# Experts' chunks: rows turned by TensorE instead of by a transposing DMA

### What is the reference?

```python
vals, idx = jax.lax.top_k(probs, K)                                   # K = 2, E = 8
h = jax.nn.relu(jnp.einsum('bsd,edo->ebso', x, w1) + b1[:, None, None, :])
h = jax.nn.relu(jnp.einsum('ebso,eop->ebsp', h, w2) + b2[:, None, None, :])
y = jax.nn.relu(jnp.einsum('ebso,eop->ebsp', h, w3) + b3[:, None, None, :])
onehot = jax.nn.one_hot(idx, E, dtype=x.dtype)
w_tok = jnp.einsum('bske,bsk->bse', onehot, vals)
ind = onehot.max(axis=2)
v = jnp.einsum('ebso,bse->eo', y, w_tok)
out = jnp.einsum('bse,eo->bso', ind, v)
```

### Which lines change?

The rows of a chunk are loaded by SyncE as they lie, into `xr`. TensorE turns them with 16 f16 transposes of 128x128 into two PSUM banks, and one ScalarE copy takes them to `xt`, which has two buffers in place of four. This is done one chunk ahead: TensorE turns chunk s+1 before layer 1 of chunk s, and ScalarE copies it at the head of its round. The accumulators have three pairs of PSUM banks in place of four. Weights, biases, packing and broadcast are issued by GpSimd in the order that they had on SyncE; the rows no longer wait for `dve_y` but for the transposes of the chunk four earlier.

```diff
--- before.py
+++ after.py
@@ -1314,7 +1314,10 @@
         w = sb("w", [P, BUF, 3, 2, KT, C], F16)
         bias = sb("bias", [P, BUF, 3, KT])
         wb = sb("wb", [P, BUF, CH])
-        xt = sb("xt", [P, BUF, 2 * KT, CH], F16)
+        xr = sb("xr", [P, BUF, TPC, C], I32)
+        xt = sb("xt", [P, 2, 2 * KT, CH], F16)
+        id16 = sb("id16", [P, P], F16)
+        id_ready, turned, xt_ready = sem("id_ready"), sem("turned"), sem("xt_ready")
         hf = [sb(f"hf{l}", [P, KT, CH]) for l in range(2)]
         hh = [sb(f"hh{l}", [P, 2, KT, CH], F16) for l in range(2)]
         hl = [sb(f"hl{l}", [P, 2, KT, CH], F16) for l in range(2)]
@@ -1335,46 +1338,70 @@
                                                          sem("o_ready"), sem("x_done"))
 
         SEQ = [(l, s - l) for s in range(NCK + 2) for l in range(3) if 0 <= s - l < NCK]
-        PAIR = {key: n % 4 for n, key in enumerate(SEQ)}
+        PAIR = {key: n % 3 for n, key in enumerate(SEQ)}
+        TURN = ps[:, 6:8, :].rearrange("p a n -> p (a n)").bitcast(F16).rearrange("p (k n) -> p k n", k=2 * KT)
         block = c.enter_context(nc.Block())
 
         @block.sync
         def _(sp):
+            for cc in range(NCK):
+                x = cc % BUF
+                if cc >= BUF:
+                    sp.wait_ge(turned, cc - BUF + 1)
+                sp.dma_start(xr[:, x], g.d_rows[cc * CH:(cc + 1) * CH, 0:C].rearrange("(t p) c -> p t c", p=P))\
+                  .then_inc(x_ld[x], 16)
+
+        @block.gpsimd
+        def _(pool):
             def pack(cc):
                 if cc >= 2:
-                    sp.wait_ge(wb_ld[(cc - 2) % BUF], 16 * ((cc - 2) // BUF + 1))
-                sp.dma_start(g.d_ws[cc % 2].unsqueeze(1), g.d_rows[cc * CH:(cc + 1) * CH, C:C + 1],
-                             allow_slow_non_contiguous=True).then_inc(packed[cc % 2], 16)
+                    pool.wait_ge(wb_ld[(cc - 2) % BUF], 16 * ((cc - 2) // BUF + 1))
+                pool.dma_start(g.d_ws[cc % 2].unsqueeze(1), g.d_rows[cc * CH:(cc + 1) * CH, C:C + 1],
+                               allow_slow_non_contiguous=True).then_inc(packed[cc % 2], 16)
 
             pack(0)
             for cc in range(NCK):
                 x = cc % BUF
                 if cc >= BUF:
-                    sp.wait_ge(dve_y, cc - BUF + 1)
-                e = sp.value_load(g.owner[0:1, cc:cc + 1], min_val=0, max_val=E - 1)
-                sp.dma_start(w[:, x].rearrange("p l h k c -> p (l h k c)"),
-                             g.d_w[bass.ds(e, 1)].rearrange("e p n -> p (e n)")).then_inc(w_ld[x], 16)
-                sp.dma_start(bias[:, x], g.i["b"][bass.ds(e, 1)].rearrange("e p l k -> p (e l) k")).then_inc(w_ld[x], 16)
-                sp.dma_start_transpose(xt[:, x], g.d_rows[cc * CH:(cc + 1) * CH, 0:C].bitcast(F16)).then_inc(x_ld[x], 16)
+                    pool.wait_ge(dve_y, cc - BUF + 1)
+                e = pool.value_load(g.owner[0:1, cc:cc + 1], min_val=0, max_val=E - 1)
+                pool.dma_start(w[:, x].rearrange("p l h k c -> p (l h k c)"),
+                               g.d_w[bass.ds(e, 1)].rearrange("e p n -> p (e n)")).then_inc(w_ld[x], 16)
+                pool.dma_start(bias[:, x], g.i["b"][bass.ds(e, 1)].rearrange("e p l k -> p (e l) k")).then_inc(w_ld[x], 16)
                 if cc + 1 < NCK:
                     pack(cc + 1)
-                sp.wait_ge(packed[cc % 2], 16 * (cc // 2 + 1))
-                sp.dma_start(wb[:, x], g.d_ws[cc % 2:cc % 2 + 1, :].bitcast(F32).to_broadcast([P, CH]))\
-                  .then_inc(wb_ld[x], 16)
+                pool.wait_ge(packed[cc % 2], 16 * (cc // 2 + 1))
+                pool.dma_start(wb[:, x], g.d_ws[cc % 2:cc % 2 + 1, :].bitcast(F32).to_broadcast([P, CH]))\
+                    .then_inc(wb_ld[x], 16)
 
         @block.tensor
         def _(pe):
+            def turn(cc):
+                x = cc % BUF
+                rows = xr[:, x].bitcast(F16)
+                pe.wait_ge(x_ld[x], 16 * (cc // BUF + 1))
+                if cc:
+                    pe.wait_ge(xt_ready, cc)
+                for k in range(2 * KT):
+                    for t in range(TPC):
+                        ins = pe.transpose(TURN[:, k, t * P:(t + 1) * P], rows[:, t, k * P:(k + 1) * P], id16[:, :])
+                ins.then_inc(turned, 1)
+
+            pe.wait_ge(id_ready, 1)
+            turn(0)
             for n, (l, cc) in enumerate(SEQ):
                 x = cc % BUF
                 if l == 0:
+                    if cc + 1 < NCK:
+                        turn(cc + 1)
                     pe.wait_ge(w_ld[x], 32 * (cc // BUF + 1))
-                    pe.wait_ge(x_ld[x], 16 * (cc // BUF + 1))
-                    xh, xl = xt[:, x, 0:KT], xt[:, x, KT:]
+                    pe.wait_ge(xt_ready, cc + 1)
+                    xh, xl = xt[:, cc % 2, 0:KT], xt[:, cc % 2, KT:]
                 else:
                     pe.wait_ge(dve_h[l - 1], cc + 1)
                     xh, xl = hh[l - 1][:, cc % 2], hl[l - 1][:, cc % 2]
-                if n >= 4:
-                    m, before = SEQ[n - 4]
+                if n >= 3:
+                    m, before = SEQ[n - 3]
                     pe.wait_ge(act_h[m] if m < 2 else dve_y, before + 1)
                 for o in range(KT):
                     parts = [(w[:, x, l, h, k, o * P:(o + 1) * P], v[:, k, :]) for k in range(KT)
@@ -1403,7 +1430,16 @@
 
         @block.scalar
         def _(act):
+            def take(cc):
+                act.wait_ge(turned, cc + 1)
+                if cc >= 2:
+                    act.wait_ge(ready[0], cc - 1)
+                act.activation(xt[:, cc % 2], TURN, ACT.Copy).then_inc(xt_ready, 1)
+
+            take(0)
             for s in range(NCK + 3):
+                if s + 1 < NCK:
+                    take(s + 1)
                 for l in range(2):
                     cc = s - l
                     if 0 <= cc < NCK:
@@ -1424,6 +1460,7 @@
 
         @block.vector
         def _(dve):
+            dve.tensor_copy(id16[:, :], g.ident[:, :]).then_inc(id_ready, 1)
             for s in range(NCK + 2):
                 for l in range(2):
                     cc = s - l
```

### Where does the old version spend its time?

The page is one execution under the profiler, slowest core; times in us unless marked ns, Lnnn a source line. Parts: engine busy times, 40 slices in busy tenths (PEclk is TensorE's granted clock), DMA queues, the critical chain, the costliest instruction groups (busy, mean ns, idle before and its releaser), DMA issues. The chain is left out here.

```text
span 2264.3 us, 33869 instructions
## 1 busy us (share of the span) xinstructions
PE 1705.7 (75%) x12260; PEld 825.9 (36%) x12260; DVE 1213.2 (54%) x3100; ACT 817.4 (36%) x1114; POOL 234.8 (10%) x264
## 2 busy tenths in 40 slices
PE   4774378999999999999994544006667788899978
PEld 3332012333333333333332422002223254799656
DVE  4674687787878787878720244103434345100366
ACT  0331044566656665666673023002323222000133
POOL 1001492000000000000000300640000000000011
PEclk8897589999999999999997866558989869899989
DMA  5235841303031212212001400247887800674011
GB/s 175 90 115 152 168 139 41 82 13 80 16 66 31 61 34 57 39 52 44 36 13 46 147 2 1 91 93 126 121 119 132 115 5 0 209 234 155 1 38 46
DMA packets 140113, 180.35 MB, mean 80 GB/s; under 512 B 73985, under 2 KB 111010, under 8 KB 134690
## 3 DMA queue, kind: packets, MB, share of 16 engines
q1 hardware_dynamic: 126848, 133.97, 26.5%
q0 software_dynamic: 12032, 42.07, 5.4%
q10 hardware_dynamic: 1090, 2.36, 0.3%
HBM read 107.32 MB, written 57.85 MB: 73 GB/s over the span
## 5 line engine op out<-in xcount | busy, mean ns | idle before, releaser
L858 ACT ACTIVATE at_pr<-ps 128x1024 f32<-128x1024 f32 (+3 forms) x640 | 548.8, 894 | 359.7 <-PE ps L798 231.3
L892 DVE TENSOR_REDUCE at_mx<-ps 128x1 f32<-128x512 f32 x768 | 488.7, 685 | 170.8 <-PE ps L748 161.1
L795 PE MATMUL ps<-at_sq,at_sk 64*128 64x512 f16 (+3 forms) x2560 | 344.8, 348 | 21.5 <-DMA at_sq<-at_mr 17.7
L748 PE MATMUL ps<-at_sk,at_sq 64*128 64x512 f16 (+3 forms) x1280 | 235.9, 365 | 114.5 <-DMA at_vl<-d_va 43.1
L774 PE MATMUL ps<-at_pr,at_vl 128*32 128x512 f32 (+3 forms) x2560 | 300.4, 541 | 0.1
L1383 PE MATMUL ps<-ex_xt,ex_w 128*128 128x512 f16 x276 | 91.9, 502 | 194.0 <-DMA ex_xt<-d_rows 117.2
L889 DVE CUSTOM_DVE_ANT_0 at_seen<-ps,later 128x384 bf16<-128x384 f32 (+3 forms) x512 | 229.9, 487 | 5.4 <-issue 3.8
L798 PE MATMUL ps<-bq,bk 64*128 64x512 f16 (+3 forms) x1280 | 224.5, 347 | 0.0
L748 PEld LDWEIGHTS ps<-at_sk,at_sq 64*128 64x128 f16 x1280 | 62.0, 94 | 411.3 <-DVE at_mx L892 219.1
L1414 ACT ACTIVATE ex_hf<-ps,ex_bias 128x512 f32<-128x512 f32 x92 | 58.3, 684 | 318.4 <-PE ps L1383 318.4
L1434 DVE CAST ex_hh<-ex_hf 128x1024 f16<-128x1024 f32 x46 | 31.9, 694 | 241.8 <-ACT ex_hf L1414 241.8
(11 more groups left out here) (231 smaller groups left out, 1925.1 us busy)
## 6 DMA issues: line engine op xcount, KB each, us to landing
mi_tz<-d_z SPq DMA_DIRECT2D x32, 1024.0 KB, 5.1
ex_w<-d_w SPq DMA_DIRECT2D x23, 768.0 KB, 10.4
d_rows<-at_nil POOLq DMA_DIRECT2D x32, 379.5 KB, 3.0
d_va<-pj_va SPq DMA_DIRECT2D x8, 1024.0 KB, 3.9
at_vl<-d_va SPq DMA_DIRECT2D x8, 1024.0 KB, 13.1
d_o<-at_oc POOLq DMA_DIRECT2D x32, 256.0 KB, 2.3
at_pw<-in_w POOLq DMA_DIRECT2D x24, 256.0 KB, 3.3
d_w<-at_ph POOLq DMA_DIRECT2D x24, 256.0 KB, 2.4
```

What stands on the lines that cost most here:

```text
L748: ins = pe.matmul(ps[:, MAXB + (slot + r) % RING, 0:hi_ - lo], sq[half[r], b, i, 0, qb * P:(qb + 1) * P], sk[half[r], b, i, 0, lo:hi_], st ...
L795: pe.matmul(ps[:, 2 * f + r, off:CH], sk[half[r], b, f, part, k], sq[half[r], b, f, part, q], start=part == 0, stop=False)
L858: act.activation(pr[:, n % 2, f, :, off:CH], ps[:, 2 * f:2 * f + 2, off:CH], ACT.Exp, scale=INV_SCALE).then_inc(exp_done[f], 1)
L892: ins = dve.tensor_reduce(dst, src, AX.X, ALU.max)
```

### What were the times without the change?

| | before |
|---|---|
| median of three runs | 2265.79 us |
| the profiled execution, its span | 2266.03 us, 2264.3 us |
| experts' first transfer issued | 1511.17 us |
| first and last time that layer 1 starts on TensorE | 1528.44 and 1807.54 us |
| from 1660 to 1720 us: TensorE, VectorE, ScalarE busy | 43.07, 24.90, 17.49 us of 60 |
| the same stretch: granted TensorE clock, DMA share | 0.87, 0.77 |
| transposing load, 23 of them: time in SyncE's queue, median | 9.331 us |
| transposing load: from issue to landing, median | 11.8 us |

### Did it help?

Change in run time: -2.3%.

The changed kernel takes 2213.61 us (median of eight runs, 2210.97 to 2216.74) against 2265.52 us, a ratio of 0.9767 with a 95% interval of 0.9752 to 0.9782: 52 us less. The prediction was 2203 us, with 2182 to 2242 us as its range.

A forecast was written before the change was run, and what follows sets the result against it. The prediction took SyncE's queue, held by the transposing load, as the bound: rounds of 10 us instead of 12.73 over 22 save 60 us, an earlier start some 4 us, together 64 us, to 2202 us; it predicted 2203 us, range 2182 to 2242 us.

The forecast's parts named there:

- The main cause: Experts' stage: the transposing load holds SyncE's queue 8.39 to 9.68 us of 12.73 us a chunk; the change removes it.
- The start: First chunk's layer 1: first matmul some 4 us earlier, since the first rows need no transposing load.
- The step that was off: Experts' rounds: 10 us instead of 12.73 over 22 rounds, saving 60 us, with TensorE the limit if weights arrive in time.
- TensorE's work: Per round: three layers about 8 us, sixteen f16 transposes at most 2.2 us, so 9.2 to 10.2 us.
- The weights: Weight loads: 768 KB lands in 4 to 6 us, plus about 2 us for owner's load and issue; fits narrowly.
- The way to the slower side: GpSimd's loop: packing 512 single weights takes 3.9 us, the loop could reach 14 us a chunk, about 2290 us; slower 0.07.
- The other half of that story: GpSimd's loop: other issues and a wait for the packing in every turn help bring it to 14 us a chunk.

### Why was the prediction right, and where its sum was off?

**The main cause was named rightly.** The prediction held that the transposing load bound the experts' stage and that turning the rows on TensorE frees it. With the turning alone moved to TensorE and all transfers left on SyncE the kernel took 2212.24 us, ratio 0.9763, against 0.9767 for the whole change. With the transposing load kept and only the other transfers moved to GpSimd it took 2256.06 us, ratio 0.9935. So the gain comes from the load that is gone, and the second issuing engine is not needed for it.

**How the load held up the round was only half seen.** The prediction blamed SyncE's queue, where the load sat 8.39 to 9.68 us and the other transfers of a chunk waited behind it. The load was what TensorE waited for: in the trace of the kernel before, layer 1 starts within 0.15 us of the landing of its rows in 22 of 23 rounds, when weights and biases had been there for 1.5 us or more. But the time in the queue is no fixed price of issuing. Had it been, moving the others out of that queue would have freed them; instead the weights took 11.0 us to land in the execution profiled, against 10.4 us before. And with the other transfers on GpSimd, six buffers and a packing that waits for no broadcast, the transposing loads had SyncE's queue to themselves and still filled it, 11.2 us each; a round took 11.55 us and the kernel 2239.01 us, beside 2256.53 us for the kernel before on that chip. What bound the stage is the rate at which transposing loads are carried out beside the other transfers. The load cuts 512 KB into 2080 packets of 252 bytes (47,840 for 23 chunks, where the plain load has 12,144 of about 1 KB), and the time of all packets was 10.4 us a chunk before and is 7.1 us now; that the small packets are the reason is not shown. The Trainium skill ("DMA: Bandwidth & Descriptors", section "Issuing engines are not separate DMA queues") says that all issuing engines share the same 16 DMA engines and a second one saves only the time to issue; these runs agree, with 0.9763 for one queue and 0.9767 for two. The same page of the Trainium skill gives a transposing load 261 GB/s, measured on one kernel (section "Latency and other measured facts"); here, with other transfers beside it, 512 KB per 9.33 us in the queue is 56 GB/s, and the load that landed soonest, after 5.0 us, had 104 GB/s. For this kernel the measurement decides.

**The start was priced rightly.** Layer 1 of the first chunk was to start some 4 us earlier; it starts 3.6 us earlier (1528.44 to 1524.82 us).

**The step that was off is the round, and its limit.** The prediction took 10 us a round, from a TensorE that would be the limit at 9.2 to 10.2 us, with weights that would land in 4 to 6 us, plus 2 us for the issue, just in time. The round is 10.43 us; 0.43 x 22 = 9.5 us is nearly the whole distance from 2203 to 2213.61 us. Behind the near hit stand two errors of opposite sign, so that it came so near is in part luck. TensorE's work was priced too high: sixteen f16 transposes take 1.06 us, not 2.2 us, and a round that waits for nothing is 8.66 us. The weights were priced too low: they land after 7.7 us, and the biases behind them, for which layer 1 waits too, 9.1 us after the issue of the weights. That rows and broadcast move at the same time may be why; no run holds them back. A weight buffer is freed after layer 3 of the chunk four earlier, that is at the start of the round ahead of its use. The round that starts layer 1 at 1642.15 us shows the sum: layer 3's last step ends at 1643.44 us (1642.04 + 1.40), the next chunk's weights are issued at 1644.69 us, 2.54 us into the round, and 8.18 us later, at 1652.87 us, TensorE can go on, behind a wait of 1.89 us for the biases. That makes the round 10.72 us, and faster work on TensorE would not shorten it. Not every round is so: in the one before, the weights came sooner and it took 8.66 us. TensorE waited for weights and biases in 14 rounds, 33.1 us in all; it was not the limit that the prediction took it for.

**A second wait, not foreseen at its place, gives about the same length.** Each packing of token weights waits until the broadcast before it has landed, 9.2 us, and only then is the next broadcast issued: at first, with buffers still free, the broadcasts left at 1522.71, 1532.77 and 1542.94 us, 10.1 us apart. Six buffers for weights, biases and broadcast alone gave a ratio of 0.9702, with 9.84 us a round in the trace; a packing that waits for no broadcast alone gave 0.9746 (not told apart from 0.9767), with 9.86 us; both together gave 0.9612, 2182.34 us, at 9.30 us a round, most of them 8.66 us. So both waits held up the round. By the ratios the two edits together give more than the two apart (1.55 points against 0.65 and 0.21), by the rounds about their sum (1.13 us against 0.59 and 0.57), so how far one wait hid the other is open.

**The way to the slower side did not come.** It was a GpSimd that would spend 3.9 us on packing 512 single weights. The issue took 0.64 us; the price had been taken from an indirect transfer, which this isn't. The other half of that story, a wait in every turn of the loop, did come in part, as the wait for the broadcast (17 times, 61.4 us), but it made the loop 10.1 us long and not 14.

**What stays open.** The packing without its wait ran on another chip than the run with six buffers, so which of the two waits weighs more is not settled; that both must go for the full gain is. What in a transposing load costs the time, the small packets or the turning, is open too.

### What carries over to other kernels?

When a load that transposes runs beside other loads, look at the packets and at all landings in the trace, not only at the queue where it was issued: a long time in the queue can come from the transfers in flight and not from the issuing. Here neither another issuing engine (0.65%) nor more buffers with it (0.8%) bought much, and taking the transposing load away gave 2.3% with a single issuing engine. Turning f16 rows on a TensorE that waits anyway costs its work and one PSUM copy, both cheap here (1.06 and 1.88 us a chunk). When one limit goes, work out for every prefetch loop the time from the release of a buffer to the landing of its next load: where two such loops are of about equal length, the full gain takes freeing both.

### What did the runs show of the hardware that was not expected?

- A transposing load of 512 KB of f16 from DRAM, the only kind of transfer on its queue, went out as 2080 packets of about 252 bytes, and with several in flight landed after a median of 24.1 us; the plain load of the same rows takes 528 packets and lands after 9.6 us.
- Sixteen f16 transposes of 128x128 on TensorE take 1.06 us together at a granted clock of 1.00, though each record shows 219 ns; the ScalarE copy of their 128x2048 f16 result from PSUM takes 1.88 us.
- GpSimd's issue of a transfer with 512 single 4-byte elements takes 0.64 us, hardly more than that of 768 KB of weights (0.53 us).
- The time that a transposing load holds the queue of its issuing engine is not fixed: 2.99 to 11.08 us in the kernel before, and 2.30 to 21.74 us where several were in flight.
- A wait of TensorE can cost more than itself: twelve matmuls took 5.30 us behind a wait of 3.72 us, at a granted clock of 0.50 (the lower level, 1.2 GHz), 4.29 us behind one of 6.32 us, at 0.64 in the mean, and 2.76 us behind one of 1.89 us, at 1.00 (2.4 GHz). From 1541 to 1720 us the granted clock was 0.88 before, with waits in most rounds, and 0.94 after.
